# A small vision tower on one core: loads divided over two DMA queues

**Trace summary.** The page is one execution under the profiler, slowest core; times in us unless marked ns, Lnnn a source line. Parts: engine busy times, 40 slices in busy tenths (PEclk is TensorE's granted clock), DMA queues, the critical chain, the costliest instruction groups (busy, mean ns, idle before and its releaser), DMA issues.

```text
span 57.1 us, 1019 instructions
## 1 busy us (share of the span) xinstructions
PE 47.3 (83%) x308; PEld 38.1 (67%) x308; DVE 35.0 (61%) x149; ACT 30.1 (53%) x78; POOL 22.5 (39%) x36
## 2 busy tenths in 40 slices
PE   2999909899659999999999999999776878589700
PEld 1768708699449999997999998864323447267500
DVE  1000082420005399799945796999999999999720
ACT  5300002212499502346566659938949989899200
POOL 4700000340001996994840040053765959950000
PEclk9999999999999999999999999999999999999999
DMA  0689989999999100000000000000000000000262
GB/s 0 174 224 279 230 241 283 272 225 224 379 375 332 64 0 0 11 0 0 0 6 0 0 0 0 0 11 0 0 0 6 0 0 0 0 0 0 67 187 71
DMA packets 3714, 5.23 MB, mean 92 GB/s; under 512 B 1099, under 2 KB 2877, under 8 KB 3613
## 3 DMA queue, kind: packets, MB, share of 16 engines
q1 hardware_dynamic: 3709, 5.17, 32.2%
HBM read 4.71 MB, written 0.45 MB: 90 GB/s over the span
## 4 chain that ended last, share of the span: by engine, by line
PE 38%; DMA 17%; DVE 17%; SPq 9%; POOL 5%; issue 5%; ACT 1%; DVEq 1%
DMA patch_sb<-patches_dram 17%; PE psum L739 11%; PE psum L783 6%; PE psum L806 5%; DVE y_sb L605 4%; PE psum L859 4%; PE psum L793 3%; POOL yg_sb L337 2%; SPq L273 2%; POOL rinv L329 2%; DVE alpha L543 2%; SPq L272 2%; PE psum L772 2%; PE psum L824 2%; DVE st L522 2%
## 5 line engine op out<-in xcount | busy, mean ns | idle before, releaser
L739 PE MATMUL psum<-wtok_sb,patch_sb 128*128 128x192 f32 (+1 forms) x60 | 13.0, 357 | 2.6 <-DMA wtok_sb<-w_tok_dram 1.4
L739 PEld LDWEIGHTS psum<-wtok_sb,patch_sb 128*128 128x128 f32 (+1 forms) x60 | 10.4, 200 | 3.9 <-DMA patch_sb<-patches_dram 3.0
L885 PE MATMUL psum<-warm_sb 128*128 128x256 bf16 x39 | 6.9, 337 | 1.0 <-DVE warm_sb L700 1.0
L370 ACT ACTIVATE h_sb<-psum 128x192 f32<-128x192 f32 (+1 forms) x5 | 1.6, 324 | 10.3 <-PE psum L754 10.3
L315 POOL TENSOR_TENSOR rstd<-ve,expo 128x1 f32<-128x1 f32 (+1 forms) x5 | 3.6, 728 | 8.4 <-DVE ve L490 8.3
L329 POOL TENSOR_TENSOR rinv<-ve,expo 128x1 f32<-128x1 f32 (+1 forms) x5 | 3.2, 651 | 9.4 <-DVE ve L533 9.4
L885 PEld LDWEIGHTS psum<-warm_sb 128*128 128x128 bf16 x39 | 4.6, 119 | 2.6 <-DVE warm_sb L700 1.0
L337 POOL TENSOR_TENSOR yg_sb<-y_sb,gout_sb 128x512 f32<-128x512 f32 x4 | 5.1, 1276 | 2.2 <-DVE y_sb L605 2.2
L480 DVE BATCH_NORM_STATS2 st<-h_sb 128x6 f32<-128x192 f32 (+1 forms) x5 | 1.7, 348 | 6.7 <-ACT h_sb L370 6.7
L783 PE MATMUL psum<-xT_sb,a_sb 96*96 96x128 f32 (+1 forms) x40 | 4.8, 268 | 0.0
L783 PEld LDWEIGHTS psum<-xT_sb,a_sb 96*96 96x96 f32 x40 | 4.5, 163 | 0.1
(11 more groups left out here) (99 smaller groups left out, 108.8 us busy)
## 6 DMA issues: line engine op xcount, KB each, us to landing
patch_sb<-patches_dram SPq DMA_DIRECT2D x3, 384.0 KB, 9.9
win_f<-w_in_dram SPq DMA_DIRECT2D x1, 768.0 KB, 9.8
wtok_sb<-w_tok_dram SPq DMA_DIRECT2D x3, 192.0 KB, 3.6
patch_sb<-patches_dram SPq DMA_DIRECT2D x3, 128.0 KB, 2.7
wout_f<-w_out_dram SPq DMA_DIRECT2D x1, 384.0 KB, 10.1
out_dram<-out_sb SPq DMA_DIRECT2D x2, 192.0 KB, 2.3
wqk_sb<-w_qk_dram SPq DMA_DIRECT2D x1, 288.0 KB, 5.6
gout_sb<-g_out_dram SPq DMA_DIRECT2D x1, 256.0 KB, 8.0
```

The source lines that it names most:

```text
L739: nc.tensor.matmul(in_embed[t][0:n, 0:D], patch_sb[:, t, k, 0:n], wtok_sb[:, k, :], start=(k == 0), stop=False)
L885: nc.tensor.matmul(in_warm[:, 0:2 * P], warm_sb[:, 0:P], warm_sb[:], start=True, stop=True)
```

**Old kernel.**

| what | value |
|---|---|
| time, median of 3 | 59.15 us (58.73 to 59.25) |
| profiled execution's span | 57.1 us |
| TensorE matmul busy | 47.3 us (83%) |
| VectorE busy | 35.0 us (61%) |
| ScalarE busy | 30.1 us (53%) |
| GpSimd busy | 22.5 us (39%) |
| HBM read, written | 4.71 MB, 0.45 MB |
| granted TensorE clock | 9 tenths or more in all 40 slices |

**Task.**

```python
h = tok_ref(x, W, b)                       # 768 -> 192 per patch
h = concatenate([cls_tok, h], axis=1)      # 37 tokens an image
h = h + attn_ref(layernorm(h), W_proj)     # attn_ref(x) = x + softmax(QK^T + causal) V
h = h + ffn_ref(layernorm(h), w_in, w_out, g_in, g_out)
# bitlinear(x, w, g): x = rmsnorm(x) * g, rounded to 8 bits by the row's maximum
#   w = clip(round(w / s), -1, 1) * s  with  s = max(mean(abs(w)), 1e-5)
# ffn: up, gate = split(bitlinear(h, w_in, g_in)); bitlinear(silu(gate) * up, w_out, g_out)
```

**Patch.** SyncE's queue now holds the patches, one transfer for each tile in order of the tiles, and behind them the FFN input weight. All other loads are issued by ScalarE at the start of its program, in the order shown. The first embedding waits for the whole of patch tile 0. Orders of the engines, PSUM banks and all other waits are as they were.

```diff
         @block.sync
         def _(sp):
-            for p in range(EMBED_PARTS):
-                part = slice(PART_CH * p, PART_CH * (p + 1))
-                sp.dma_start(patch_sb[:, 0, part], patches[:, 0, part]).then_inc(s_patch0[p], 16)
-                sp.dma_start(wtok_sb[:, part], w_tok[:, part]).then_inc(s_wtok[p], 16)
-                if p == EMBED_PARTS - 2:
-                    sp.dma_start(token_sb[:], token_rows).then_inc(s_token, 16)
-            sp.dma_start(wqk_sb[:], w_qk).then_inc(s_wqk, 16)
-            sp.dma_start(patch_sb[:, 1], patches[:, 1]).then_inc(s_patch[1], 16)
-            sp.dma_start(wv_sb[:], w_v).then_inc(s_wv, 16)
+            for t in range(TILES):
+                sp.dma_start(patch_sb[:, t, :, 0:SIZE[t]], patches[:, t, :, 0:SIZE[t]]).then_inc(s_patch[t], 16)
             sp.dma_start(win_f[:], w_in).then_inc(s_win, 16)
-            sp.dma_start(mask_sb[:], mask).then_inc(s_mask, 16)
-            sp.dma_start(patch_sb[:, 2], patches[:, 2]).then_inc(s_patch[2], 16)
-            sp.dma_start(wout_f[:], w_out).then_inc(s_wout, 16)
-            for t in range(3, TILES):
-                sp.dma_start(patch_sb[:, t, :, 0:SIZE[t]], patches[:, t, :, 0:SIZE[t]]).then_inc(s_patch[t], 16)
-
-            sp.dma_start(gin_sb[:], g_in.partition_broadcast(P)).then_inc(s_gin, 16)
-            sp.dma_start(gout_sb[:], g_out.partition_broadcast(P)).then_inc(s_gout, 16)
...
         @block.scalar
         def _(act):
+            for p in range(EMBED_PARTS):
+                part = slice(PART_CH * p, PART_CH * (p + 1))
+                nc.scalar.dma_start(wtok_sb[:, part], w_tok[:, part]).then_inc(s_wtok[p], 16)
+            nc.scalar.dma_start(token_sb[:], token_rows).then_inc(s_token, 16)
+            nc.scalar.dma_start(wqk_sb[:], w_qk).then_inc(s_wqk, 16)
+            nc.scalar.dma_start(wv_sb[:], w_v).then_inc(s_wv, 16)
+            nc.scalar.dma_start(mask_sb[:], mask).then_inc(s_mask, 16)
+            nc.scalar.dma_start(wout_f[:], w_out).then_inc(s_wout, 16)
+            nc.scalar.dma_start(gin_sb[:], g_in.partition_broadcast(P)).then_inc(s_gin, 16)
+            nc.scalar.dma_start(gout_sb[:], g_out.partition_broadcast(P)).then_inc(s_gout, 16)
...
             def embed(t, p):
                 n = SIZE[t]
                 if t == 0:
-                    pe.wait_ge(s_patch0[p], 16)
+                    if p == 0:
+                        pe.wait_ge(s_patch[0], 16)
                     pe.wait_ge(s_wtok[p], 16)
```

More of the change, by code:

```diff
@@ L177, in build @@
         s_wtok = [sem(f"s_wtok{p}") for p in range(EMBED_PARTS)]
-        s_patch0 = [sem(f"s_patch0_{p}") for p in range(EMBED_PARTS)]
         s_patch = [sem(f"s_patch{t}") for t in range(TILES)]
```

**Outcome.** Change in run time: +5.6%.

The time rose from 58.94 us (median of 4 runs, 58.43 to 59.25) to 62.27 us (median of 4, 61.90 to 62.33). The ratio is 1.056, with a 95% interval of 1.049 to 1.064. The profiled execution's span is 60.4 us, where it was 57.1.

What follows compares the result with a forecast made beforehand. The prediction took the kernel, where the change acts, as bound by the arrival of loads and then by TensorE. Its terms, 1.9 - 0.1 = +1.8 us, gave 60.95 us, with a range of 59.1 to 62.7 us.

Steps and rivals of the forecast that it cites:

- the weight's move to the end of its queue: SyncE's queue: FFN input weight goes from the middle to last place, landing later; kernel slower by over 1%, chance 0.70.
- a delay of the sum matmul: TensorE's nearly unbroken chain in fixed order from the sum matmul: what delays that matmul delays the end.
- The likeliest landing is 17.0 us: 1.9 us later: FFN input weight, last on SyncE's queue: lands 1.9 us later than 15.1 us, so the sum matmul starts near 19.1 us.
- 50 to 60% of the transfers: Assumed share of SyncE's queue beside ScalarE's, putting its 2,544 KB through at 17.0 to 18.5 us.
- 4.2 to 4.6 MB: Total moved on both queues when SyncE's 2,544 KB are through, which the rates put at 17.0 to 18.5 us.
- The 0.3 us that the forecast took off for the undivided patch tile 0: Load arrival on SyncE's queue: undividing patch tile 0 takes perhaps 0.3 us off, as an estimate.
- may come 0.5 to 2 us later, but this ends ahead of that wait and adds nothing: Token rows, at 7.17 us before, share their time with patches; 0.5 to 2 us delay, nothing added to the time.
- The gain from patch tiles 2 to 4: TensorE's wait for patch tile 2: earlier tiles can win only its 1.09 us; the sum subtracts 0.1 us.
- The way to the other side: Two queues keep 375 GB/s, 4.6 MB in by about 14.6 us, time about 58.4 us; faster by over 1%, chance 0.16.

**Why the prediction was right in direction and range, and where its steps missed.**

The main cause of the 3.3 us: the change puts the FFN input weight last on SyncE's queue, and it becomes the last load that is waited for. It is usable at 18.51 us instead of 15.11, 3.40 us later; ScalarE's sum of its absolute values and TensorE's matmul that adds that sum over the partitions follow it (20.59 us instead of 17.16), and all TensorE work stands behind that sum matmul in a fixed order, so the 3.4 us reach the end as 3.3 us of span. Only 0.92 us less late stands a second cause of the same kind: the loads of the first tile's embedding and of attention (the head) now share the transfers with patches that nobody needs yet. Each of the two is enough for most of the loss: with the wait for the weight taken out and all transfers kept, the kernel still took 61.87 us against 62.27.

- **That the weight's move to the end of its queue costs the kernel time: right.** Moving only this load behind the patches, in the kernel before and on its one queue, gave 65.98 us against 58.70.
- **That a delay of the sum matmul goes through to the end one for one: right** for the changed kernel (3.43 us there, 3.3 us in the span). It is not a rule: with only this load moved on the one queue, a delay of 4.15 us became 8.0 us of span, with TensorE idle for 5.87 us and then at half its clock for 5.7 us.
- **"The likeliest landing is 17.0 us: 1.9 us later": mis-sized; it was 18.51 us, 3.40 us later.** Three parts went into it. The forecast gave SyncE's queue 50 to 60% of the transfers and took 60% as the likeliest. By 15.1 us the rates of the changed kernel sum to 4.3 MB, of which ScalarE's queue can have had no more than its 2.11, so SyncE's had at least 2.2 MB, or 51%; of all loads it had 2.6 of 4.7 MB, or 55%. So the share lay inside the forecast's range and below its likeliest value. Second, the "4.2 to 4.6 MB" are 4,240 and 4,602 KB of 1,024 bytes, that is 4.34 and 4.71 MB in the unit of the rates, which the rates before reach near 17.7 and 19.5 us and not at 17.3 and 18.5 us. Third, it took the moving of the bytes for the landing: in the changed kernel no load bytes move from 17.5 us on, and the weight is usable about 1 us later. Transfers that as a whole ended about 2 us earlier than before made up for a part of this. The 0.3 us that the forecast took off for the undivided patch tile 0 is shown by no run.
- **The token rows "may come 0.5 to 2 us later, but this ends ahead of that wait and adds nothing": missed.** They came 2.89 us later, and the half clock that followed TensorE's idle time was not foreseen: the product of the QK weight took 2.77 us instead of 1.54. The head was through at 19.66 us. That is ahead of 20.59, but behind the 19.1 us at which the forecast had the sum matmul, so with the forecast landing the head would have set the time. With the wait for the weight taken out and all transfers kept, the kernel still took 61.87 us (60.75 to 62.06) against 62.27. Only when the later patches were held back too, until the token rows had landed, did these come at 8.41 us instead of 10.06, and the time to 59.24 to 60.44 us in three executions; a fourth took 69.97 us, at a mean granted clock of 0.665.
- **The gain from patch tiles 2 to 4, 1.09 us at the most and 0.1 us in the sum: no gain shows.** The 1.09 us wait for tile 2 went away, but the sum matmul behind it waits 0.92 us for the weight's sum. The 0.1 us itself came from no row.
- **The way to the other side, two queues that keep 375 GB/s: half of it happened.** The three slices that it leaned on have 379, 375 and 332 GB/s, 362 in the mean. Slices of the changed kernel from 3 to 7.5 us moved 385 to 408 GB/s, but the rate fell to 236 GB/s in a later one, and the last bytes moved shortly before 17.5 us, not by 14.6. The whole was faster and the load that matters was still later. Whether the second queue, the longer rows of undivided patch tile 0 or the mix of loads made the early slices faster is not settled; on one queue, with only the input weight moved to its end, one slice also reached 401 GB/s. The Trainium skill, page "DMA: Bandwidth & Descriptors", section "Issuing engines are not separate DMA queues", says that transfers started by different engines run on the same 16 DMA engines and interleave. By that rule the second queue adds no engines, and the trace agrees on the interleaving: by 15.1 us SyncE's queue had moved at least 2.2 MB while ScalarE's moved its 2.1.

Undoing one of the two causes alone gives little or nothing back, and this is what the forecast's picture of separate, additive terms could not show. With the weight issued third on SyncE's queue it landed at 11.2 us, but the token rows moved from 10.06 to 13.42 us and the kernel took 65.53 us (64.42 to 65.64). With the wait for the weight taken out instead, it took 61.87 us, as above.

**What to carry to other kernels.**

When loads are divided over two queues, write down for each load what is ahead of it on its own queue and what runs beside it on the other, in the order in which the work needs them; a queue of loads that are not yet needed takes bandwidth from one that is. Look for the operation that sits between load and the in-order engine (here a sum of a weight on ScalarE, with one matmul in TensorE's list): its load is worth more than its place in the computation says. When two arrivals lie within a microsecond of each other, test each by taking its wait out with the transfers kept, since moving one transfer moves the other.

**What the runs showed of the hardware that was not expected.**

- The granted clock fell around idle time of TensorE, and the lower level lasted for differing times. In the changed kernel TensorE was nearly idle from 9.5 to 12.0 us and then at 0.50 for 3.2 us. With ScalarE's sum taken from the patches, so that it no longer waits for the weight, TensorE was nearly idle from 9.4 to 11.9 us and then at 0.50 for 5.3 us. With the input weight third on SyncE's queue, four matmuls behind only 1.50 us of idle time already took 1.65 us, against 0.92 us for the same four in the changed kernel.
- The two queues did not share the transfers evenly over time. By the packets in the trace of the changed kernel, SyncE's queue had moved 1.56 MB by 9 us and ScalarE's 0.87 MB; from 9 to 13 us it was 0.19 and 0.95 MB. The head's loads got the smaller part while they were needed.
- The recorded clock can miss such a stretch. With the token rows issued ahead of the last third of the token weight, the page shows 9 tenths or more in all 40 slices, but the matmuls of the QK product took 528 ns each, as in the changed kernel at a granted 0.50 (524 ns). So here the durations of the same matmul in two traces were the better witness.
- Between the last load bytes and the first use of the load lay about 1 us: in the changed kernel no bytes moved from 17.5 us on, and the weight was usable at 18.51 us.
